# Summing all four scan directions in the last direction's bank and keeping y in SBUF

## The diff under test

The last direction (rows backwards) starts its bank from the stored rows and, by a second identity matmul, from the stored columns, which are read from `ytok` in the order of the bank. Its 12 tiles are not stored; ScalarE writes them to SBUF with the same partition as in the bank. Phase 3 reads y there: its loads of y and GpSimd's sum are gone. Phase 3 and 4 take the tokens in that order: x is reloaded from an input laid out so, the residual writes x1 permuted, and the output of a chunk goes out in four transfers. The arena grows by 512 numbers in each partition.

```diff
-        "arena": sb("arena", [128, 5 * L]),
+        "arena": sb("arena", [128, 4 * L + (NSEG - 1) * BANKS * DI]),
...
+def y_tokens(keep, seg):
+    if seg == 0:
+        flat = keep["reps"][:, 4 * 2 * SEG:4 * 2 * SEG + BANKS * DI]
+    else:
+        flat = keep["arena"][:, 4 * L + (seg - 1) * BANKS * DI:4 * L + seg * BANKS * DI]
+    return flat.rearrange("p (b c) -> p b c", c=DI)
+def token_slice(x1, e, m):
+    return x1[:, e * CH + m * 128:e * CH + (m + 1) * 128]
...
+    YC_RING = 3
+    FINAL = DIRECTIONS.index(LAST_DIRECTION) * NSEG * DB
...
+        def ycol_slot(X):
+            return (X - FINAL + 2) % YC_RING
...
+            def load_ycol(X):
+                if X < FINAL:
+                    return
+                step, db = divmod(X, DB)
+                if step * DB == FINAL:
+                    for done in (FINAL - DB + db, FINAL - 2 * DB + db):
+                        sp.wait_ge(y_stored[done % 2], 64 * (done // 2 + 1))
+                slot = ycol_slot(X)
+                by_columns = ytok[1].rearrange("(o b m h) c -> m o h b c", o=2, b=BANKS, m=4)
+                rows_of = slice(segment(step) * SEG // W, (segment(step) + 1) * SEG // W)
+                need(sp, y_started, X - YC_RING + 1 if X - YC_RING >= FINAL else 0)
+                for m in range(4):
+                    for o in range(2):
+                        sp.dma_start(yout[m * TB + o:(m + 1) * TB:2, slot, :].rearrange("p (b d) -> p b d", d=DW),
+                                     by_columns[m, o, rows_of, :, db * DW:(db + 1) * DW]).then_inc(ycol_loaded[slot], 16)
             def store_y(X):
+                if X >= FINAL:
+                    return
                 sp.wait_ge(y_out, X + 1)
...
                     load_yprev(X + 1)
+                    load_ycol(X + 1)
...
             sp.wait_ge(u_done, PAIRS)
             for e in range(NSEG):
-                sp.dma_start(keep["reps"][0:C, e * SEG:(e + 1) * SEG], a["xT"][:, e * SEG:(e + 1) * SEG]).then_inc(keep["x_loaded"], 16)
+                sp.dma_start(keep["reps"][0:C, e * SEG:(e + 1) * SEG], a["xP"][:, e * SEG:(e + 1) * SEG]).then_inc(keep["x_loaded"], 16)
             for parity in range(2):
-                sp.wait_ge(y_stored[parity], 64 * (TILES // 2))
+                sp.wait_ge(y_stored[parity], 64 * (FINAL // 2))
             sp.wait_ge(keep["x_loaded"], 16 * NSEG)
...
             def take_y(X):
                 act.wait_ge(y_mm, (X + 1) * NG * BANKS)
-                need(act, y_stored[X % 2], 64 * (X // 2))
-                nc.scalar.activation(yout[:, X % 2, :], ybank[:, :], ACT.Copy).then_inc(y_out, 1)
+                if X < FINAL:
+                    need(act, y_stored[X % 2], 64 * (X // 2))
+                    place, source = yout[:, X % 2, :], ybank[:, :]
+                else:
+                    step, db = divmod(X, DB)
+                    place = y_tokens(keep, segment(step))[:, :, db * DW:(db + 1) * DW]
+                    source = ybank[:, :].rearrange("p (b d) -> p b d", d=DW)
...
                     pe.wait_ge(yprev_loaded[X % 2], 64 * backward_tiles(X))
-                    nc.tensor.matmul(ybank[:, :], keep["ident"][:, :], yprev[:, X % 2, :], start=True, stop=True
-                                     ).then_inc(y_started, 1)
+                    last = nc.tensor.matmul(ybank[:, :], keep["ident"][:, :], yprev[:, X % 2, :], start=True, stop=X < FINAL)
+                    if X >= FINAL:
+                        slot = ycol_slot(X)
+                        pe.wait_ge(ycol_loaded[slot], 128 * ((X - FINAL) // YC_RING + 1))
+                        last = nc.tensor.matmul(ybank[:, :], keep["ident"][:, :], yout[:, slot, :], start=False, stop=True)
+                    last.then_inc(y_started, 1)
...
-        y_rows = keep["arena"][:, 0:TJ * DI].rearrange("p (j c) -> p j c", c=DI)
-        y_cols = keep["arena"][:, TJ * DI:2 * TJ * DI].rearrange("p (j c) -> p j c", c=DI)
...
+        def y_chunk(e):
+            return y_tokens(keep, e // 2)[:, e % 2 * 4:e % 2 * 4 + 4, :]
...
-            def load_y(e):
-                part = slice(e * TS, (e + 1) * TS)
-                sp.dma_start(y_rows[:, part, :], ytok[0, e * SEG:(e + 1) * SEG, :].rearrange("(j p) c -> p j c", p=128)
-                             ).then_inc(y_loaded[e], 16)
-                by_columns = ytok[1, :, :].rearrange("(w j o) c -> o w j c", w=W, o=2)
-                for odd in range(2):
-                    sp.dma_start(y_cols[odd * W:(odd + 1) * W, part, :], by_columns[odd, :, part, :]).then_inc(y_loaded[e], 16)
-            load_y(0)
-            load_y(1)
             for dst, src in ((norm[:, :, :], a["norm"]), (wo[:, :, :], a["wo"])):
                 sp.dma_start(dst, src).then_inc(w_loaded, 16)
-            for e in range(2, NSEG):
-                load_y(e)
             for name in LATE:
...
-            def add_orders(e):
-                if e % 2 == 0:
-                    pool.wait_ge(y_loaded[e // 2], 48)
-                part = slice(4 * e, 4 * (e + 1))
-                nc.gpsimd.tensor_tensor(y_rows[:, part, :], y_rows[:, part, :], y_cols[:, part, :], ALU.add).then_inc(y_done, 1)
-            for e in range(NCH):
-                add_orders(e)
...
-                dve.wait_ge(y_done, e + 1)
                 need(dve, ymv_done, e - 1)
                 for j in range(4):
-                    last = nc.vector.bn_stats(yst[:, e % 2, j, :], y_rows[:, 4 * e + j, :])
+                    last = nc.vector.bn_stats(yst[:, e % 2, j, :], y_chunk(e)[:, j, :])
...
             def residual(e):
                 dve.wait_ge(out_mm, e + 1)
-                nc.vector.tensor_tensor(x1[0:C, cols(e)], xin[:, cols(e)], pout[:, :], ALU.add).then_inc(x1_done, 1)
+                nc.vector.tensor_tensor(x1[0:C, cols(e)].rearrange("p (m b i) -> p b m i", m=4, b=4),
+                                        xin[:, cols(e)].rearrange("p (b m i) -> p b m i", m=4, b=4),
+                                        pout[:, :].rearrange("p (b m i) -> p b m i", m=4, b=4), ALU.add).then_inc(x1_done, 1)
...
-        tokens = out.rearrange("h w c -> (h w) c").rearrange("(g p j) c -> g p j c", p=128, j=4)
+        tokens = out.rearrange("h w c -> (h w) c").rearrange("(s i q b m) c -> s q b i (m c)", s=NSEG, i=TB, q=2, b=4)
...
                 sp.wait_ge(res_done, g + 1)
-                sp.dma_start(tokens[g, :, :, :], res[:, g % 2, :, :]).then_inc(stored[g % 2], 16)
+                for b in range(4):
+                    sp.dma_start(tokens[g // 2, g % 2, b], res[b * TB:(b + 1) * TB, g % 2, :, :].rearrange("p j c -> p (j c)")
...
-                                            x1[:, g * CH + j:(g + 1) * CH:4], att[:, :], start=True, stop=True)
+                                            token_slice(x1, g, j), att[:, :], start=True, stop=True)
...
+    channels = [f["x"][b].reshape(L, C).T for b in range(CORES)]
+    lanes = [x.reshape(C, NSEG, TB, BANKS, 4).transpose(0, 1, 3, 4, 2).reshape(C, L) for x in channels]
+    images = [dict(shared, in_xT=np.ascontiguousarray(x), in_xP=np.ascontiguousarray(p)) for x, p in zip(channels, lanes)]
```

More of the change, by code:

```diff
@@ L41 @@
 NTB = SEG // TB
+BANKS = SEG // 128
+LAST_DIRECTION = 2
 DIRECTIONS = (0, 1, 3, 2)
@@ L491, in phase2 @@
     SQ = DB * NG
-    BANKS = SEG // 128
+    YC_RING = 3
+    FINAL = DIRECTIONS.index(LAST_DIRECTION) * NSEG * DB
     UP = 3
@@ L531, in phase2 @@
         state = sb("state", [128, SQ * NP])
-        yout = sb("yout", [128, 2, CH])
+        yout = sb("yout", [128, YC_RING, CH])
         yprev = sb("yprev", [128, 2, CH])
@@ L543, in phase2 @@
         yprev_loaded = [sem("yprev_loaded_even"), sem("yprev_loaded_odd")]
+        ycol_loaded = [sem(f"ycol_loaded_{n}") for n in range(YC_RING)]
         y_stored = [sem("y_stored_even"), sem("y_stored_odd")]
@@ L769, in take_y @@
                 act.wait_ge(y_mm, (X + 1) * NG * BANKS)
-                need(act, y_stored[X % 2], 64 * (X // 2))
-                nc.scalar.activation(yout[:, X % 2, :], ybank[:, :], ACT.Copy).then_inc(y_out, 1)
+                if X < FINAL:
[5 more added lines that the diff above has]
+                    source = ybank[:, :].rearrange("p (b d) -> p b d", d=DW)
+                nc.scalar.activation(place, source, ACT.Copy).then_inc(y_out, 1)
             decay(0)
@@ L872, in late_weights, with phase3 @@
     }
-def phase3(nc, a, late, ytok, keep, x1, rstd, att):
+def phase3(nc, a, late, keep, x1, rstd, att):
     LAST = 7
@@ L888, in phase3 @@
         aff = sb("p3_aff", [HALF, 2, CT, CH])
-        gate = keep["reps"][0:HALF, L:3 * L].rearrange("p (t l) -> p t l", t=CT)
+        gate = keep["arena"][0:HALF, 0:2 * L].rearrange("p (t l) -> p t l", t=CT)
         yst = sb("p3_yst", [128, 2, 4, 6])
@@ L908, in phase3 @@
         late_loaded = sem("p3_late_loaded")
-        y_loaded = [sem(f"p3_y_loaded_{e}") for e in range(NSEG)]
         setup = sem("p3_setup")
@@ L913, in phase3 @@
         silu_done = sem("p3_silu_done")
-        y_done = sem("p3_y_done")
```

(31 more changed lines are left out.)

## The computation

```python
xs = jnp.stack([x0, x1, x0[..., ::-1], x1[..., ::-1]], axis=1)   # x1: columns
def step(hs, inp):
    xt, dt, Bt, Ct = inp
    dA = jnp.exp(dt[..., None] * As)
    hs = hs * dA + (dt * xt)[..., None] * Bt[:, :, None, :]
    return (hs, jnp.einsum('bkdn,bkn->bkd', hs, Ct))
_, ys = lax.scan(step, h0, ...)
...
y0 = ys[:, 0] + ys[:, 2, :, ::-1]
y1 = ys[:, 1] + ys[:, 3, :, ::-1]
y = y0 + y1.reshape(b, d, w, h).transpose(0, 1, 3, 2).reshape(b, d, L)
...
y = (y - mu) * lax.rsqrt(var + 1e-05) * out_norm_w + out_norm_b
y = y * jax.nn.silu(z)
return y @ out_proj_w.T
...
x = x + conv(_gn(x)); t = tokens(x)
t = t + attn(_ln_t(t)); t = t + ffn(_ln_t(t))
```

## The kernel as it stood

| what | value |
|---|---|
| span of the profiled execution, slowest core (core 7) | 1356.8 us |
| spans of the 8 cores | 1348.7 to 1356.8 us |
| VectorE (DVE) busy | 1106.5 us, 82% |
| GpSimd (POOL) busy | 1044.8 us, 77% |
| TensorE (PE) busy | 972.1 us, 72% |
| ScalarE (ACT) busy | 955.7 us, 70% |
| 860 to 1170 us (scans): GpSimd, VectorE, ScalarE, TensorE busy | 310.0, 294.6, 261.1, 240.2 us |
| 1180 to 1240 us: GpSimd, VectorE, ScalarE, TensorE busy | 11.9, 16.2, 21.7, 29.2 us |
| DMA traffic | 173.41 MB |

### Profiler output for the unedited kernel

The page is one execution under the profiler, slowest core; times in us unless marked ns, Lnnn a source line. Parts: engine busy times, 40 slices in busy tenths (PEclk is TensorE's granted clock), DMA queues, the critical chain, the costliest instruction groups (busy, mean ns, idle before and its releaser), DMA issues. The chain is left out here.

```text
span 1356.8 us, 39347 instructions; the slowest of 8 cores (1348.7 to 1356.8 us)
## 1 busy us (share of the span) xinstructions
PE 972.1 (72%) x16926; PEld 732.0 (54%) x16926; DVE 1106.5 (82%) x984; ACT 955.7 (70%) x1368; POOL 1044.8 (77%) x372
## 2 busy tenths in 40 slices
PE   5985036887877777677778687877777787852985
PEld 2331025666766666565656565666666565621664
DVE  2980058999999989999998998999999999914777
ACT  3447126897978888887979697878878797832324
POOL 0000059999999999999999999999999999714404
PEclk9998558998999999999999898989999898975756
DMA  3129985756565565858577767677785763065001
GB/s 71 37 72 309 261 180 129 153 120 148 122 144 128 119 150 109 160 109 155 115 146 163 154 114 168 139 131 161 144 184 115 165 130 83 18 148 112 1 1 47
DMA packets 140692, 173.41 MB, mean 128 GB/s; under 512 B 98694, under 2 KB 108646, under 8 KB 139238
## 3 DMA queue, kind: packets, MB, share of 16 engines
q1 hardware_dynamic: 139654, 160.41, 56.0%
q10 hardware_dynamic: 864, 10.49, 2.4%
HBM read 135.71 MB, written 35.13 MB: 126 GB/s over the span
## 5 line engine op out<-in xcount | busy, mean ns | idle before, releaser
L687 POOL TENSOR_TENSOR u<-dtx,reps 128x2048 f32<-128x2048 f32 x192 | 876.6, 4609 | 12.5 <-DMA reps<-rows 11.2
L735 DVE TENSOR_TENSOR_SCAN arena<-dA,state,u 128x1024 f32<-128x1024 f32 x288 | 656.3, 2335 | 36.8 <-POOL u L687 27.0
L817 PE MATMUL pT<-ident,arena 128*128 128x128 f32 x3072 | 480.4, 303 | 162.3 <-ACT hT L766 80.5
L760 ACT ACTIVATE dA<-dt,Aneg 128x1024 f32<-128x1024 f32 x384 | 432.6, 1127 | 172.6 <-DVE arena L735 143.1
L817 PEld LDWEIGHTS pT<-ident,arena 128*128 128x128 f32 x3072 | 404.4, 197 | 226.9 <-ACT hT L766 108.3
L766 ACT ACTIVATE hT<-pT 128x512 f32<-128x512 f32 x768 | 418.1, 596 | 43.3 <-PE pT L817 42.6
L830 PE MATMUL ybank<-hT,arena 128*32 128x64 f32 x12288 | 279.2, 227 | 122.7 <-ACT hT L766 97.4
L830 PEld LDWEIGHTS ybank<-hT,arena 128*32 128x32 f32 x12288 | 201.3, 112 | 191.5 <-ACT hT L766 131.9
L735 DVE TENSOR_TENSOR_SCAN arena<-dA,u 128x1024 f32<-128x1024 f32 x96 | 214.1, 2275 | 66.5 <-POOL u L687 62.7
L676 POOL TENSOR_TENSOR dtx<-dt,x 128x1024 f32<-128x1024 f32 x48 | 115.6, 2408 | 171.5 <-DMA x<-xs 165.6
L717 DVE TENSOR_TENSOR arena<-pmask,ccol 128x512 f32<-128x512 f32 x128 | 81.0, 675 | 0.5 <-PE ybank L830 0.5
(11 more groups left out here) (138 smaller groups left out, 579.5 us busy)
## 6 DMA issues: line engine op xcount, KB each, us to landing
reps<-rows SPq DMA_DIRECT2D x256, 256.0 KB, 7.5
dt<-dts SPq DMA_DIRECT2D x96, 256.0 KB, 5.0
x<-xs SPq DMA_DIRECT2D x96, 256.0 KB, 5.3
ytok<-yout SPq DMA_DIRECT2D x192, 64.0 KB, 3.5
dts<-arena ACTq DMA_DIRECT2D x4, 2048.0 KB, 24.6
yprev<-ytok SPq DMA_DIRECT2D x96, 64.0 KB, 4.3
xs<-reps SPq DMA_DIRECT2D x8, 384.0 KB, 3.0
xs<-arena SPq DMA_DIRECT2D x2, 1536.0 KB, 12.7
```

Source lines behind the costliest of these rows:

```text
L687: nc.gpsimd.tensor_tensor(u[:, P % UP, :, :], dtx2[:, X % 2, :].unsqueeze(1).broadcast_to([128, 2, SEG]), reps[:, rep_slot(step, j), :, :] ...
L735: nc.vector.tensor_tensor_scan(h[:, G % HQ, np, turn], dA[:, U % 2, turn], u[:, U // 2 % UP, U % 2, turn], state[:, col:col + 1] if step % ...
L760: nc.scalar.activation(dA[:, U % 2, :], dt2[:, X % DT_RING, :], ACT.Exp, scale=keep["Aneg"][:, col:col + 1]).then_inc(exp_done, 1)
L817: last = nc.tensor.transpose(pT[:, n % 2, m * 128:(m + 1) * 128], quad[:, 4 * b + m:NP * SEG:TB], keep["ident"][:, :])
```

## Expected

GpSimd was taken to bound the kernel while the scans run. Terms: 1357.7 - 11.7 (hand-over gap) - 17.4 (to first normalisation) + 2 (added work) + 1.5 (tail) = 1332.1 us; predicted 1332 us, range 1324 to 1341.

## Measured

Faster: a run takes 2.3% less time than it did.

Four runs of the changed kernel took 1323.28 to 1330.5 us, median 1328.68 us, against 1357.61 us before: a ratio of 0.9774 (95% interval 0.9755 to 0.9793), 28.9 us less. The profiled execution, one of the four and the shortest, has a slowest core of 1321.5 us; the other three had slowest cores of 1326.2 to 1328.7 us.

A forecast was written before the change was run, and what follows sets the result against it.

The forecast's parts named there:

- Both halves of the gain: Between scans and next block: 11.7 us saved by issuing x earlier, 17.4 us by dropping y loads and sums.
- the gain at the hand-over: From scans to first normalisation: gap 13.2 to 1.5 us, then 39.4 to 22 us; 11.7 and 17.4 us saved.
- the cost of the added work: Last direction's extra identity matmuls (13.5 us of TensorE) and column loads: 0 to 6 us reach the end, say 2.
- The stretch from the last copy of y to the gate projection: Gap after the scans: x issued once the last u is done, so 13.2 us shrinks to 1.5, saving 11.7.
- the stretch up to the first normalisation: From the next block's first matmul: 39.4 us falls to 22 without y loads and sums, 17.4 us saved.
- the gate projection at 18.8 us: Start of the next block: this projection and the 1.3 us table load become the limit before the first normalisation.
- The prediction named this: Gate projection after the scans: without long idle time TensorE may run it faster; not counted, no size given.
- TensorE and SyncE's queue have room: Last direction: both can absorb the added matmuls and loads, so only 0 to 6 us, say 2, reach the end.
- the strongest rival: Last direction: added work holds TensorE, decays and scans 2.5 us at each of twelve tiles, 30 us; 1360 us; slower overall 0.02.
- The tail: End of the kernel: output stored in four transfers per chunk instead of one, adding about 1.5 us.

## Afterwards

### Why the prediction was right, and where its steps missed

The prediction was 1332 us, range 1324 to 1341; the kernel took 1328.7 us. Both halves of the gain were named rightly, and two terms were mis-sized: the gain at the hand-over came out 4 us larger than forecast, and the cost of the added work 2 to 3 us larger and for another reason. The two misses go opposite ways, so part of the closeness is luck.

**The main cause: y no longer goes through HBM at the hand-over.** The loads of y held the statistics of the next block, which the first normalisation waits for. With those loads alone put back, into memory nobody reads and without GpSimd's sum, the kernel took 1348.35 us, and the first matmul of the gate projection stood 38.9 us ahead of the first normalisation, as before the change (38.7), against 18.0 us in the changed kernel. That stretch, from 38.7 to 18.0 us, is 20.7 us of the gain, forecast at 17.4.

**The second cause: the last store no longer stands ahead of the reload of x.** The stretch from the last copy of y to the gate projection fell from 13.3 to 0.9 us, 12.4 us (forecast 11.7). With the reload of x delayed until the last copy, the changed kernel took 1338.46 us and the gap was 9.4 us. The kernel before, with nothing done but the reload moved ahead of that store, took 1349.27 us against 1359.71, and its gap was 5.1 us. The reload itself needed nothing from the store: the wait for the last tile of y, in front of the store, also held the reload behind it in SyncE's queue. The Trainium skill, DMA: Bandwidth & Descriptors, section "Anatomy of one DMA — SWDGE (gpsimd) path", says of transfers that GpSimd issues that the DMA engines do not wait on semaphores and that any such wait happens on the issuing sequencer before dispatch. The trace shows the same in SyncE's queue: the reload was issued at 1194.82 us before, and at 1181.16 us once nothing waited ahead of it.

**Mis-sized: the stretch up to the first normalisation, 22 us forecast, 18.0 measured.** The forecast took the gate projection at 18.8 us, as the slowest core of the kernel before had it (its median core took 17.8 us). It took 15.2 us, since TensorE went from the scans to it with 1 us of idle time and a granted clock of 1.00 throughout; before, after 13.9 us of idle time, it began at 0.50. The prediction named this and left it out of the sum. With TensorE made idle for 9.6 us ahead of it, the projection of the changed kernel took 17.8 us and the stretch 20.6 us; so 2.6 of the 4 us are the clock. The Trainium skill, TensorE: Matmul & The Clock Gate, Part 1, says that the default state is throttled and that activity releases the throttle; the granted clocks here, 0.50 at the start of a projection behind idle time and 1.00 later in it, agree.

**Mis-sized, and for a wrong reason: the added work of the last direction, 2 us forecast, 4 to 5 measured.** The forecast said that TensorE and SyncE's queue have room for the eight loads of columns and the second identity matmul of each of the 12 tiles. TensorE had it: the added matmuls kept it busy for 12.3 us (13.5 forecast), and the scans of the last direction took 243.9 us in the median core, against 243.8 without this work and before the change. So the strongest rival, that the added work would hold the scans by 2.5 us at each tile, did not occur. The queue had no room to spare. Without this work the kernel took 1323.57 us on the same chip where the changed one took 1331.53; over nine runs of each the medians are 5.1 us apart and the means 4.3. Most of it is a cost of single cores: the slowest core lay 5.9 us above the median core with the added work and 3.3 us without. On one core GpSimd stood 4.7 us waiting for its rows, whose loads were issued behind the eight loads of columns, 5.8 us of SyncE's queue per tile, and its last direction took 4.7 us longer than the others'. Such waits, 0.2 to 6.2 us, show on 5 of 32 core records with these loads and on none of 32 without. That all 4 to 5 us come this way is not shown. The median core was 1.6 us slower with the added work, which no profile places; the longest runs were not profiled; and the loads and the matmul were only taken out together.

**Of the sum behind the y loads, 2.2 us counted.** GpSimd's sums were 14.2 us of work, nearly all of it done while later loads were under way. From the landing of the last load to the first normalisation 6.2 us passed in the kernel before, and 4.0 us with the loads kept and the sum left out. The whole stretch was not shorter there (38.9 against 38.7 us), because the last load landed 2.3 us later; why is open. What the sum's removal alone would give was not run; by these rows it is about 2 us.

**The small ones.** The tail grew: from the start of the last result on GpSimd to the end of the slowest core it was 3.3 us before and 4.3 us after (1.5 us more forecast, 1.1 measured). The pipeline from the first normalisation to the attention took 52.4 us before and 51.6 and 52.2 us in the two profiles of the changed kernel, which is no difference against a spread of 50.8 to 55.5 us between cores.

The sum with measured terms: 1357.6 - 12.4 - 20.7 + 5 + 1.1 = 1330.6 us, against 1328.7 and 1331.5 us in the two sets of runs. It mixes medians of cores with times of slowest cores, so it can't be closer than a few us. For the median core alone the stages give 32.0 us less (12.4 + 20.7 - 1.1), and it took 30.4 us less on the chip where both kernels ran (1352.0 and 1321.6 us).

### What to carry to other kernels

Look at what the last item in a queue waits for, and what stands behind it that could have been issued long before: moving one reload ahead of one store gave 10 us of 1360 here, in a kernel whose engines were 70% busy or more. Data that a later block needs in the layout in which a bank gives it is worth keeping in SBUF, and the price is read from the issuing queue, not only from the compute engines: many small transfers on the queue that feeds the limiting engine came back here as its waits, on some cores only, so the median core and the slowest must both be looked at. When a stage loses a long wait, price its first matmuls at the clock of the busy stretch before it.

### What was not expected of the hardware

Eight loads of 32 KB each took SyncE 5.0 to 8.4 us to issue, 5.8 in the median, or 0.7 us apiece. The four stores of 64 KB that they replace had taken 2.6 us in the median, as much apiece for twice the bytes. The Trainium skill, DMA: Bandwidth & Descriptors, section "Issuing engines are not separate DMA queues", calls the sequencer's time to initiate a DMA usually small relative to the DMA itself. For one of these loads the trace has 0.7 us of issue against 3.2 us to landing, about a fifth. But the issues stand one behind the other: together they took 5.8 us of some 20 us per tile, longer than one of them takes to land in the median.

The weight loads of the attention matmul read x1 at a stride of four numbers before and side by side after. Core 0 before, and cores 0 and 5 after (ns: shortest, median, longest):

```profile
L1382 PEld LDWEIGHTS p_patt<-att,x x64: 307/330/333, 1296.4 to 1326.3; 97*128 97x128 f32 x64
```

```profile
L1412 PEld LDWEIGHTS p_patt<-att,x x64: 186/192/338, 1258.1 to 1287.7; 97*128 97x128 f32 x64
```

```profile
L1412 PEld LDWEIGHTS p_patt<-att,x x64: 186/288/338, 1264.1 to 1293.7; 97*128 97x128 f32 x64
```

The median of a core is misleading here, as about half of these loads ran at a granted clock of 0.50 and half at 1.00. Taken apart by the clock at which they ran, on core 0, the loads at 1.00 fell from 329 to 190 ns, and those at 0.50 did not (332 and 337 ns). So they became faster only at the 2.4 GHz level. The stage as a whole did not become faster (30.0 and 29.7 us from its first to its last such matmul on core 0), where TensorE waited 10.0 and 13.8 us for VectorE. That the stride is the cause was not tried by itself.
